# The mixture-of-experts stage of a two-layer decoder: from pairs of tiles in loops to a chain of single tiles

## The chip, the cores and the metric

The kernel runs on 1 core of one Trainium2 chip. The metric is the device time in microseconds. Three runs of the kernel before took 2999.76, 3007.01 and 3005.98 us; the median is 3005.98. One execution was also recorded by the hardware profiler; it took 3002.99 us.

## The reference, cut to what matters

The input is x of 16 x 56 rows of 256 numbers in float32. Two decoder layers follow, each with self-attention, cross-attention over 1500 context rows and a feed-forward part. The last part of the second layer is the only one that the change touches: a mixture of 16 experts with 64 hidden units each, and a shared expert of 256 hidden units.

```python
router_logits = x @ gate_w.T
routing = softmax(router_logits)
topw, sel = top_k(routing, 2);  topw = topw / sum(topw)
combine = zeros((T, E)).at[arange(T)[:, None], sel].set(topw)
hmid = silu(einsum('th,eih->tei', x, w1)) * einsum('th,eih->tei', x, w3)
moe_out = einsum('tei,ehi->th', hmid * combine[:, :, None], w2)
shared = silu(x @ ws_gate.T) * (x @ ws_up.T) @ ws_down.T
shared = sigmoid(x @ shared_gate_w.T) * shared
return moe_out + shared
```

Here x is the layer-normalised row, and the result is added to the row before the norm. The kernel computes all experts for all rows and multiplies by the combine weights, which are zero for all but two experts of a row.

## The kernel before, in words

Each engine has its own program, and they meet at semaphores. A `Step` is a semaphore with a count per index: `wait(eng, step, j)` makes an engine wait until the step is done for tile j. The rows are eight tiles (`NT`) of 112 rows (`R`), and two buffers (`G = 2`) are kept of nearly everything, so a tile j uses buffer j % 2 (`g`). All arithmetic is in float32, which TensorE (PE) does in more than one pass, so one product in the code is two PE instructions in the trace.

The expert stage (functions `tiles` at the end of each engine's program, from line 1036 on PE, 1464 on ACT, 2027 on DVE, and the last loop of `norm` on POOL, line 2117) handles two tiles at a time. A loop runs over three pairs, and the fourth pair stands behind the loop as code of its own. For one pair the work is:

- Norm: DVE takes the statistics (`norm`, lines 1506 and 1510), POOL raises to the power -1/2 in two small instructions (lines 2121 and 2123), DVE normalises (line 1514), PE transposes (`norm_T`, line 502, two transposes a tile into PSUM bank 0), ACT copies the result to `xT` (line 1103). For the next pair this is done by `between`, after the second tile's hidden transposes.
- Router: PE multiplies by `wr` into bank 7 (line 1050), DVE copies the 17 logits (line 2038) and works out maximum, difference, the two largest, their weights and the combine weights (lines 2041 to 2070), ACT does an exponential and a tanh in between (lines 1475, 1476).
- First products (line 1062): 1280 columns for the gate half (w = 0) and 1280 for the other half (w = 1), in six pieces, 24 PE instructions a tile. The 2560 columns lie without a gap over banks 1 to 5, so bank 3 holds the end of one half and the beginning of the other. ACT waits for all of them and takes the tanh of the first half (line 1480). DVE then makes three products over 1280 columns (lines 2077, 2079, 2083). Both tiles of the pair use the same banks, so PE waits for DVE's first product (line 2077) of the first tile before it starts the second tile's first products, and for its second product (line 2079) before the piece in bank 3.
- Hidden transposes (line 1078): ten transposes a tile in three groups of four, four and two, into banks 0, 7 and 0. ACT copies the first and the third group (line 1486), DVE the second (line 2088).
- Output products (`project`, line 514): 20 PE instructions a tile into bank 6, and DVE adds the result to x (`add_rows`, line 1556).

The order on PE is: router of both tiles, first products of both, then for each tile the hidden transposes and the output products, with the next pair's norm transposes between the second tile's hidden transposes and output products. On DVE the order is the same: routing of both tiles, three products of the first tile, copy, three products of the second, the next pair's norm, copy, additions.

The weights are loaded by SP (lines 484 and before) while PE does the output projection of the cross-attention ahead. When all eight tiles are added, SP sends the whole result, 896 KB, in one transfer (line 487).

```python
for w, c, n in ((0, 0, 512), (0, 512, 512), (0, 1024, 256), (1, 0, 256), (1, 256, 512), (1, 768, 512)):
    if (w, c) == (0, 0):
        pe.wait_ge(dve_h.sem, dve_h.done(j - 1) - 2)
```

## Time and profile before

| what | value |
|---|---|
| median of three runs | 3005.98 us (2999.76 to 3007.01) |
| the profiled execution's own time | 3002.99 us |
| its span, from the first to the last instruction | 3001.2 us |
| mean granted PE clock over the span | 0.952 of 2.4 GHz |
| busy PE, DVE, ACT, POOL over the span | 86%, 70%, 60%, 60% |
| DMA over the span | 58.75 MB, 20 GB/s in the mean |

Times of rows are in microseconds from the span's start, durations of one instruction in ns where marked so. A PE row's end is modelled: its matmuls overlap, so that what counts is the distance from one start to the next.
### The profile page before, as it was taken

The numbers are of one execution on the slowest core, as the hardware profiler recorded it, in microseconds if no ns is written. First come the engines' busy times: TensorE is split into PE (matmuls) and PEld (weight loads), VectorE is DVE, ScalarE is ACT, GpSimd is POOL, SyncE is SP. The second block draws the span as 40 slices with busy tenths as digits, with TensorE's granted clock in tenths as the row PEclk, the third lists the DMA queues.
The fourth block names the chain that finished last, engine by engine and source line by source line (L and its number), as shares of the span: only waits on it lengthen the run. The fifth ranks groups of instructions, "written<-read, shape, count | busy, mean of one in ns | idle before, by whom it ended". The sixth has DMA issues, their size and how long they took to land.

```text
span 3001.2 us, 55921 instructions
## 1 busy us (share of the span) xinstructions
PE 2590.0 (86%) x16378; PEld 1649.5 (55%) x16378; DVE 2112.2 (70%) x3082; ACT 1796.4 (60%) x4963; POOL 1811.9 (60%) x979
## 2 busy tenths in 40 slices
PE   6887799998999999999888887788888888888787
PEld 5554555665555556565554676445545545555454
DVE  4444688888888888888878466567777767767543
ACT  3423677776777777777764213377777767777311
POOL 0133578877777778877777122577767767777100
PEclk9887999999999999999998999799999999999799
DMA  3001000000000000000000200000000000000100
GB/s 129 0 0 32 11 21 11 17 18 20 18 20 18 20 20 18 10 20 18 20 9 8 66 8 1 26 17 15 17 14 17 14 14 17 17 12 2 54 0 13
DMA packets 50773, 58.75 MB, mean 20 GB/s; under 512 B 4740, under 2 KB 48200, under 8 KB 49608
## 3 DMA queue, kind: packets, MB, share of 16 engines
q1 hardware_dynamic: 50632, 56.76, 6.3%
q8 instruction: 102, 1.67, 0.2%
q14 instruction: 39, 0.32, 0.0%
HBM read 55.83 MB, written 0.92 MB: 19 GB/s over the span
## 4 chain that ended last, share of the span: by engine, by line
PE 55%; DVE 21%; issue 10%; ACT 9%; POOL 3%; DVEq 1%; DMA 0%; SPq 0%; ACTq 0%; POOLq 0%
PE PS L690 7%; PE PS L630 7%; PE PS L727 6%; PE PS L632 6%; PE PS L631 6%; PE PS L514 4%; DVE big L1655 4%; DVE big L1627 3%; DVE big L1732 3%; PE PS L743 3%; PE PS L1062 3%; DVE big L1643 2%; ACT scrap L1198 2%; PE PS L681 2%; PE PS L828 2%
## 5 line engine op out<-in xcount | busy, mean ns | idle before, releaser
L2161 POOL TENSOR_TENSOR rkr<-ssr,nhalf 125x16 f32<-125x16 f32 x192 | 651.2, 3404 | 212.7 <-DVE ssr L1715 210.8
L2140 POOL TENSOR_TENSOR rkr<-vek,nhalf 125x16 f32<-125x16 f32 x192 | 598.7, 3118 | 16.0
L630 PE MATMUL PS<-w_hi,c_hi 128*125 128x512 f32 x960 | 494.5, 515 | 56.1 <-ACTq L1203 31.0
L1198 ACT ACTIVATE scrap<-PS 125x128 f32<-125x128 f32 x1280 | 354.8, 277 | 147.1 <-PE PS L632 116.6
L1643 DVE TENSOR_TENSOR big<-big 125x896 f32<-125x896 f32 (+1 forms) x352 | 385.2, 1094 | 65.9 <-ACT big L1231 59.9
L1615 DVE TENSOR_REDUCE ssr<-big 125x4 f32<-125x512 f32 x448 | 298.8, 681 | 181.3 <-ACT big L1192 177.8
L1258 ACT ACTIVATE big<-big 125x896 f32<-125x896 f32 (+1 forms) x384 | 363.4, 946 | 98.0 <-POOL big L2154 76.0
L632 PE MATMUL PS<-w_hi,c_lo 128*125 128x512 f32 x960 | 382.2, 398 | 0.0
L631 PE MATMUL PS<-w_lo,c_hi 128*125 128x512 f32 x960 | 381.7, 398 | 0.0
L727 PE MATMUL PS<-big 125*128 125x448 f32 x768 | 337.0, 563 | 34.2 <-ACT big L1258 33.7
L2154 POOL TENSOR_TENSOR big<-big 125x672 f32<-125x672 f32 x192 | 344.2, 1795 | 15.5 <-ACT big L1268 15.5
L1732 DVE TENSOR_TENSOR big<-big 125x224 f32<-125x224 f32 (+2 forms) x384 | 327.6, 856 | 31.9 <-ACT big L1268 31.9
L690 PE MATMUL PS<-big,keyT 128*125 (+2 forms) x768 | 333.2, 557 | 8.5 <-ACT big L1231 8.3
L1192 ACT ACTIVATE big<-PS 125x512 f32<-125x512 f32 x448 | 266.5, 599 | 96.9 <-ACT scrap L1198 73.1
L630 PEld LDWEIGHTS PS<-w_hi,c_hi 128*125 128x125 f32 x960 | 179.4, 187 | 259.1 <-ACT big L1192 100.1
L2137 POOL TENSOR_SCALAR vek<-ssr 125x16 f32<-125x16 f32 x192 | 98.9, 515 | 324.5 <-DVE ssr L1615 279.2
L1198 ACT ACTIVATION_READ_ACCUMULATOR scrap<-PS 125x1 f32 x1280 | 249.7, 195 | 4.7 <-issue 4.7
L1627 DVE TENSOR_TENSOR big<-PS,rkr 125x896 f32<-125x896 f32 x192 | 209.6, 1092 | 30.6 <-PE PS L632 4.4
L727 PEld LDWEIGHTS PS<-big 125*128 125x128 f32 x768 | 139.3, 194 | 159.0 <-issue 90.2
L1231 ACT COPY big<-PS 125x896 f32<-125x896 f32 x192 | 174.6, 909 | 68.6 <-PE PS L690 61.0
L2121 POOL TENSOR_SCALAR lnve<-lnmv 112x1 f32<-112x1 f32 x48 | 10.7, 223 | 335.7 <-DVE lnmv L1510 334.0
L631 PEld LDWEIGHTS PS<-w_lo,c_hi 128*125 128x125 f32 x960 | 181.9, 190 | 42.0 <-issue 34.3
(239 smaller groups left out, 4541.3 us busy)
## 6 DMA issues: line engine op xcount, KB each, us to landing
big<-in_ctxT_dram SPq DMA_DIRECT2D x128, 187.5 KB, 2.4
big<-in_ctx_dram SPq DMA_DIRECT2D x64, 187.5 KB
big<-in_w_dram SPq DMA_DIRECT2D x1, 2560.0 KB, 9.3
big<-in_wq_x_dram SPq DMA_DIRECT2D x1, 2048.0 KB, 8.1
big<-in_wo_x_dram SPq DMA_DIRECT2D x1, 2048.0 KB, 16.8
big<-in_factors_dram SPq DMA_DIRECT2D x1, 2048.0 KB, 8.7
big<-in_w_dram SPq DMA_DIRECT2D x1, 1280.0 KB, 11.1
big<-in_wkT_x_dram SPq DMA_DIRECT2D x1, 1024.0 KB, 10.1
```

Source lines behind the costliest of these rows:

```text
L630: pe.matmul(out, l_hi, r_hi, start=True, stop=False)
L631: pe.matmul(out, l_hi, r_lo, start=False, stop=False)
L632: return pe.matmul(out, l_lo, r_hi, start=False, stop=not more)
L690: ins = pe.matmul(PS[0:n_rows, 2 + m, 0:W], keyT[:, t % 3, m, 0:n_rows], Qall[:, b, m, :], start=True, stop=True)
L727: ins = pe.matmul(PS[:, 4 + m, 0:W], cxn[0:n_rows, t, :], Sall[0:n_rows, t, m * W:(m + 1) * W], start=(t == 0), stop=(t == CT - 1))
L1198: ins = act.activation(scrap[0:CR, :], PS[0:CR, n % 2, h * XD:(h + 1) * XD], ACT.Square, accum_out=ssr[0:CR, t % 2, 4 * n + h:4 * n + h + 1])
L1258: act.activation(p, p, ACT.Exp, scale=scale).then_inc(act_p.sem, 1)
L1643: dve.tensor_tensor(Mx[0:n_rows, :], Mx[0:n_rows, :], Sall[0:n_rows, t, :], ALU.max)\
L1732: dve.tensor_tensor(s, s, Mb[0:n_rows, 0:DIFF[X]], ALU.subtract).then_inc(dve_d.sem, 1)
L2140: pool.tensor_tensor(rkr[0:CR, t % 6, :], vek[0:CR, t % 2, :], nhalf[0:CR, 0:H], ALU.pow)\
L2154: pool.tensor_tensor(s, s, Mb[0:n_rows, DIFF[X]:], ALU.subtract).then_inc(pool_d.sem, 1)
L2161: pool.tensor_tensor(rkr[0:n_rows, t % 6, :], ssr[0:n_rows, t % 2, :], nhalf[0:n_rows, 0:H], ALU.pow)\
```

## The change

The stage becomes a chain of single tiles, written out for all eight tiles on PE, ACT and DVE. PE takes the router and the first products of tile j, then the norm transposes of tile j + 1, then the hidden transposes and output products of tile j - 1. The two halves of the first products lie in banks 1 to 3 and 4 to 6, and PE announces each half, so that ACT can take the tanh of the first half while PE computes the second. The output products go to bank 0, which the norm transposes and two groups of hidden transposes also use. ACT makes all three copies of the hidden transposes. The result leaves in four transfers of two tiles, each when its second tile is added. The routing instructions on DVE (`router` and `combine`, left out here) are the old ones for one tile, without two increments of a semaphore that nobody reads. POOL's program is unchanged.

```diff
-        pe_h, act_th, dve_h, pe_hT, act_hT, dve_hT = (
-            step("pe_h"), step("act_th"), step("dve_h", 3), step("pe_hT"), step("act_hT"), step("dve_hT"))
+        pe_h, act_th, dve_h, pe_hT, act_hT = (
+            step("pe_h", 2), step("act_th"), step("dve_h", 3), step("pe_hT", 3), step("act_hT", 3))
...
-            wait(sp, dve_x, 7 * NT - 1)
-            sp.dma_start(out.rearrange("(j r) c -> r j c", r=R), x[0:R, :, :]).then_inc(sp_out, 16)
-            sp.wait_ge(sp_out, 16)
+            for j in range(1, NT, G):
+                wait(sp, dve_x, 6 * NT + j)
+                sp.dma_start(out.rearrange("(j r) c -> r j c", r=R)[:, j - 1:j + 1], x[0:R, j - 1:j + 1, :]).then_inc(sp_out, 16)
+            sp.wait_ge(sp_out, 16 * NT // G)
...
+            def expert_norm_T(j):
+                wait(pe, dve_xn, 5 * NT + j)
+                wait(pe, act_xT, 5 * NT + j - 1)
+                wait(pe, dve_x, 6 * NT + j - 3)
+                for k in range(KC):
+                    ins = pe.transpose(PS[:, 0, k * R:(k + 1) * R], xn[0:R, j % G, k * P:(k + 1) * P], ident[0:R, 0:R])
+                ins.then_inc(pe_xT.sem, 1)
+            def router(j):
+                wait(pe, act_xT, 5 * NT + j)
+                wait(pe, act_hT, j - 2)
+                for k in range(KC):
+                    ins = pe.matmul(PS[0:R, 7, 0:E + 1], xT[:, j % G, k], wr[:, k, :], start=(k == 0), stop=(k == KC - 1))
+                ins.then_inc(pe_lg.sem, 1)
+            def hidden(j):
+                for w in range(2):
+                    if j:
+                        pe.wait_ge(dve_h.sem, dve_h.done(j - 1) - 2 + w)
+                    for c, n in ((0, 512), (512, 512), (1024, 256)):
                         for k in range(KC):
+                            ins = pe.matmul(PS[0:R, 1 + 3 * w + c // 512, 0:n], xT[:, j % G, k],
+                                            w13[:, k, w, c:c + n], start=(k == 0), stop=(k == KC - 1))
                     ins.then_inc(pe_h.sem, 1)
+            def hidden_T(j):
+                wait(pe, dve_h, j)
+                for n in range(3):
+                    if n == 0:
+                        wait(pe, act_xT, 5 * NT + min(j + 2, NT - 1))
+                        wait(pe, dve_x, 6 * NT + j - 1)
+                    elif n == 1:
+                        wait(pe, dve_lg, min(j + 1, NT - 1))
+                    else:
+                        pe.wait_ge(act_hT.sem, act_hT.done(j) - 2)
+                    for c in range(4 * n, min(4 * n + 4, FA // P)):
+                        ins = pe.transpose(PS[:, 7 if n == 1 else 0, (c % 4) * R:(c % 4 + 1) * R],
+                                           hm[0:R, j % G, c * P:(c + 1) * P], ident[0:R, 0:R])
+                    ins.then_inc(pe_hT.sem, 1)
+            def experts_out(j):
+                wait(pe, act_hT, j)
+                project([hT[:, j % G, c] for c in range(FA // P)], [w2[:, c, :] for c in range(FA // P)], None, 0)
+            expert_norm_T(0)
+            for j in range(NT):
+                router(j)
+                hidden(j)
+                if j + 1 < NT:
+                    expert_norm_T(j + 1)
+                if j:
+                    hidden_T(j - 1)
+                    experts_out(j - 1)
+            hidden_T(NT - 1)
+            experts_out(NT - 1)
...
+            def expert_norm_T(j):
+                wait(act, pe_xT, 5 * NT + j)
+                act.copy(xT[:, j % G], PS[:, 0, 0:KC * R].rearrange("p (k r) -> p k r", k=KC)).then_inc(act_xT.sem, 1)
+            def hidden_T(j):
+                for n in range(3):
+                    act.wait_ge(pe_hT.sem, pe_hT.done(j) - 2 + n)
+                    c = min(4, FA // P - 4 * n)
+                    act.copy(hT[:, j % G, 4 * n:4 * n + c, :],
+                             PS[:, 7 if n == 1 else 0, 0:c * R].rearrange("p (c r) -> p c r", c=c)).then_inc(act_hT.sem, 1)
+            expert_norm_T(0)
+            for j in range(NT):
+                g = j % G
+                wait(act, dve_le, j)
+                act.activation(le[0:R, g, :], le[0:R, g, :], ACT.Exp).then_inc(act_le.sem, 1)
+                act.activation(lg[0:R, g, E:E + 1], lg[0:R, g, E:E + 1], ACT.Tanh, scale=0.5).then_inc(act_le.sem, 1)
+                act.wait_ge(pe_h.sem, pe_h.done(j) - 1)
+                act.activation(th[0:R, g, :], PS[0:R, 1:4, :].rearrange("p a n -> p (a n)")[:, 0:FA], ACT.Tanh,
+                               scale=0.5).then_inc(act_th.sem, 1)
+                if j + 1 < NT:
+                    expert_norm_T(j + 1)
+                if j:
+                    hidden_T(j - 1)
+            hidden_T(NT - 1)
...
+            def expert_norm(j):
+                g = j % G
+                wait(dve, dve_x, 5 * NT + j)
+                dve.bn_stats(lnst[0:R, g, :], x[0:R, j, :]).then_inc(dve_stats.sem, 1)
+                wait(dve, dve_stats, 5 * NT + j)
+                dve.bn_aggr(lnmv[0:R, g, :], lnst[0:R, g, :]).then_inc(dve_aggr.sem, 1)
+                wait(dve, pool_rs, 5 * NT + j)
+                wait(dve, pe_xT, 5 * NT + j - G)
+                dve.tensor_scalar(xn[0:R, g, :], x[0:R, j, :], lnmv[0:R, g, 0:1], lnrs[0:R, g:g + 1],
+                                  ALU.subtract, ALU.mult).then_inc(dve_xn.sem, 1)
...
+            def hidden(j):
+                g = j % G
+                wait(dve, act_th, j)
+                flat_h = hm[0:R, g, :]
+                h1, h3 = (PS[0:R, c:c + 3, :].rearrange("p a n -> p (a n)")[:, 0:FA] for c in (1, 4))
+                dve.scalar_tensor_tensor(flat_h, th[0:R, g, :], 1.0, h1, ALU.add, ALU.mult).then_inc(dve_h.sem, 1)
+                dve.wait_ge(dve_h.sem, dve_h.done(j) - 2)
+                wait(dve, pe_h, j)
+                dve.tensor_tensor(flat_h, flat_h, h3, ALU.mult).then_inc(dve_h.sem, 1)
+                dve.wait_ge(dve_h.sem, dve_h.done(j) - 1)
+                wait(dve, dve_comb, j)
+                blocks = flat_h.rearrange("p (e i) -> p e i", i=FI)
+                dve.tensor_tensor(blocks, blocks, comb[0:R, g, :].unsqueeze(2).broadcast_to([R, EW, FI]), ALU.mult)\
+                   .then_inc(dve_h.sem, 1)
+            def expert_added(j):
+                wait(dve, pe_y, 6 * NT + j)
+                dve.tensor_tensor(x[0:R, j, :], x[0:R, j, :], PS[0:R, 0, 0:D], ALU.add).then_inc(dve_x.sem, 1)
+            expert_norm(0)
+            for j in range(NT):
+                router(j)
+                if j + 1 < NT:
+                    expert_norm(j + 1)
+                combine(j)
+                hidden(j)
+                if j:
+                    expert_added(j - 1)
+            expert_added(NT - 1)
```

## Rows read from the trace of the kernel before

**Rows 1.** Stretches: us, busy PE, PEld, DVE, ACT, POOL, granted clock, DMA share, GB/s

```profile
2834.70:2881.72 47.02, 37.75 (x124) 22.30 (x125) 18.39 (x50) 6.01 (x14) 3.27 (x8) 0.85 0.00 0
2881.72:2918.45 36.73, 30.54 (x121) 18.71 (x120) 16.91 (x44) 5.32 (x12) 1.67 (x4) 1.00 0.00 0
2918.45:2959.84 41.39, 35.20 (x122) 20.73 (x120) 16.90 (x44) 5.32 (x12) 1.68 (x4) 0.88 0.00 0
2959.84:2995.83 35.99, 29.98 (x117) 18.13 (x115) 15.51 (x39) 4.63 (x10) 0.00 (x0) 1.00 0.00 1
2995.83:3001.20 5.37, 0.00 (x0) 0.00 (x0) 0.00 (x0) 0.00 (x0) 0.00 (x0) 0.80 0.57 172
```

**Rows 2.** Chain that ended last, expert stage: start us, us, what

```profile
2840.91 11.01 PE PS L1062 x24
...
2854.76 10.54 PE PS L1062 x24
...
2875.80 6.10 PE PS L514 x20
...
2883.30 8.69 PE PS L1062 x24
...
2914.17 4.46 PE PS L514 x20
...
2931.56 11.84 PE PS L1062 x24
...
2953.89 6.11 PE PS L514 x20
```

**Rows 3.** PE in order of time, second pair: start us, us, instructions, idle before

```profile
2894.82 8.85 PE L1062 MATMUL PS<-big,xT 128*112 128x512 f32 x24 [2.85 <-DVE big L2077]
...
2906.27 4.57 PE L514 MATMUL PS<-big 128*112 128x256 f32 x20 [0.43 <-ACT big L1486]
2910.68 0.93 PE L1078 MATMUL PS<-ident,big 112*128 112x112 f32 x8
2911.85 0.41 PE L1078 MATMUL PS<-ident,big 112*128 112x112 f32 x2 [0.24 <-ACT big L1486]
2912.88 0.38 PE L502 MATMUL PS<-ident,xn 112*128 112x112 f32 x2 [0.62 <-DVE xn L1514]
2913.79 0.38 PE L502 MATMUL PS<-ident,xn 112*128 112x112 f32 x2 [0.53 <-ACT xT L1103]
...
2919.47 0.57 PE L1050 MATMUL PS<-big,xT 128*112 128x17 f32 x4 [0.54 <-DVE big L2038]
2919.88 5.39 PE L1062 MATMUL PS<-big,xT 128*112 128x512 f32 x16
```

**Rows 4.** ACT and DVE in order of time, second pair

```profile
2905.02 1.48 DVE L2077 SCALAR_TENSOR_TENSOR big<-big,PS 112x1280 f32<-112x1280 f32 x1
...
2911.26 0.53 ACT L1486 COPY big<-PS 128x448 f32<-128x448 f32 x1 [5.04 <-PE PS L1078]
...
2912.29 0.35 ACT L1486 COPY big<-PS 128x224 f32<-128x224 f32 x1 [0.50 <-PE PS L1078]
```

**Rows 5.** End of the stage in order of time; then DMA issues: KB, us to landing

```profile
2990.80 4.54 PE L514 MATMUL PS<-big 128*112 128x256 f32 x20 [0.48 <-ACT big L1486]
...
2995.83 0.35 SPq L487 DMA_DIRECT2D out_dram<-x  x1
...
big<-in_ctxT_dram SPq DMA_DIRECT2D x128, 187.5 KB, 2.4
...
out_dram<-x SPq DMA_DIRECT2D x1, 896.0 KB, 4.9
...
bk_x<-in_wop_x_dram SPq DMA_DIRECT2D x1, 128.0 KB, 3.1
```

**Rows 6.** Longest stop of ACT for issue; products of a PE stage without loop

```profile
ACT scrap L1198 <- issue: 4.7, 1, 4.7
...
L1009 PE MATMUL PS<-big 128*64 128x136 f32 x64 | 5.7, 327 | 0.7 <-ACT big L1448 0.7
```

More of the change, by code:

```diff
@@ L1089, in _ @@
-            norm_T(range(G), 5 * NT)
-            with loop(pe, 0, NT // G - 1) as i:
-                tiles(i, True)
-            tiles(NT // G - 1, False)
+            def hidden_T(j):
[12 more added lines that the diff above has]
+                    ins.then_inc(pe_hT.sem, 1)
@@ L1461, in _ @@
             cross_attention(1)
-            def tiles(i, more):
-                js = [i * G + g for g in range(G)]
-                def between():
-                    if more:
-                        norm_T([j + G for j in js], 5 * NT)
-                for g, j in enumerate(js):
-                    wait(act, dve_le, j)
-                    act.activation(le[0:R, g, :], le[0:R, g, :], ACT.Exp).then_inc(act_le.sem, 1)
-                    act.activation(lg[0:R, g, E:E + 1], lg[0:R, g, E:E + 1], ACT.Tanh, scale=0.5).then_inc(act_le.sem, 1)
-                for g, j in enumerate(js):
-                    wait(act, pe_h, j)
-                    act.activation(th[0:R, g, :], PS[0:R, 1:4, :].rearrange("p a n -> p (a n)")[:, 0:FA], ACT.Tanh,
-                                   scale=0.5).then_inc(act_th.sem, 1)
-                for g, j in enumerate(js):
-                    for n in (0, 2):
-                        wait(act, pe_hT, j * 3 + n)
-                        c = min(4, FA // P - 4 * n)
-                        act.copy(hT[:, g, 4 * n:4 * n + c, :], PS[:, 0, 0:c * R].rearrange("p (c r) -> p c r", c=c))\
-                           .then_inc(act_hT.sem, 1)
-                between()
@@ L1490, in _ @@
-            norm_T(range(G), 5 * NT)
-            with loop(act, 0, NT // G - 1) as i:
-                tiles(i, True)
-            tiles(NT // G - 1, False)
+            def expert_norm_T(j):
[7 more added lines that the diff above has]
+                             PS[:, 7 if n == 1 else 0, 0:c * R].rearrange("p (c r) -> p c r", c=c)).then_inc(act_hT.sem, 1)
@@ L2091, in _ @@
-            norm(range(G), 5 * NT, 6 * NT)
-            with loop(dve, 0, NT // G - 1) as i:
-                tiles(i, True)
-            tiles(NT // G - 1, False)
+            def expert_norm(j):
[8 more added lines that the diff above has]
+                                  ALU.subtract, ALU.mult).then_inc(dve_xn.sem, 1)
@@ new lines, in router @@
+            def router(j):
+                g = j % G
+                wait(dve, pe_lg, j)
+                dve.tensor_copy(lg[0:R, g, :], PS[0:R, 7, 0:E + 1]).then_inc(dve_lg.sem, 1)
+                wait(dve, dve_lg, j)
+                dve.tensor_reduce(lm[0:R, g, :], lg[0:R, g, 0:E], AX.X, ALU.max).then_inc(dve_lm.sem, 1)
+                wait(dve, dve_lm, j)
+                dve.tensor_scalar(le[0:R, g, :], lg[0:R, g, 0:E], lm[0:R, g, :], None, ALU.subtract)\
+                   .then_inc(dve_le.sem, 1)
@@ new lines, in hidden @@
+            def hidden(j):
+                g = j % G
+                wait(dve, act_th, j)
[10 more added lines that the diff above has]
+                   .then_inc(dve_h.sem, 1)
```

125 lines of the change are left out of this document (23 added, 102 removed).

## The prediction, made before the changed kernel ran

> **What bounds the kernel now.** I first cut the span into stretches, since the change touches only the end of the program. The expert stage with the output transfer runs from 2834.70 to 3001.20 us of the span [rows 1]: 166.5 us, 5.5% of 3001.2, and all else stays as it is. The four pairs of tiles take 47.02 (with the lead-in), 36.73, 41.39 and 35.99 us, then come 5.37 us in which only the output moves. Within a pair PE is busy for 30 to 38 us, DVE for at most 18.4, ACT 6 and POOL 3.3. So PE sets the pace, and the question is what its idle time and its clock cost.
>
> Next I read the chain of waits of the stage [rows 2]. A tile's 24 first products (line 1062) take 8.69 us at the upper clock, its 20 output products (L514) 4.46. The other rows of this group are the same instructions at the lower of the two clock levels for part of the time: 11.01 us for the first tile, later 10.54, 11.84, and twice 6.1 us for the output products. Against 8.85 for a second tile at the upper clock [rows 3] and 4.46, the four later ones lose 1.69, 2.99, 1.64 and 1.65, 7.97 us in all, about 2.0 for each fall of the clock.
>
> The third view is PE in order of time in the second pair, whose mean clock was 1.00 [rows 1, 3]. Two things separate a pair from its pure work: between the first products of the two tiles PE waits 2.85 us for the tanh and for DVE's first product, because both tiles use the same banks; and after each tile's first products come transposes with waits for copies.
>
> **The change, part by part.** Per tile, in the new order, PE issues: router, first products, transposes of the next tile's normalised x, transposes of the previous tile's hidden rows, previous tile's output products. I cost that cycle from starts to starts of the second pair.
> - Router to first products: 2919.88 - 2919.47 = 0.41 us. First products 8.69 [rows 2, 3].
> - Norm transposes with the ACT copy that must free bank 0: 2913.79 - 2912.88 = 0.91 [rows 3].
> - Hidden transposes until the output products may start: they begin at 2910.68 and the first copy ends at 2911.26 + 0.53 = 2911.79. The middle copy, which DVE makes today, is now ACT's, between the other two: 0.53 more, to 2912.34 with gaps. The last two transposes start at 2911.85 with a copy from 2912.29 of 0.35; it now runs from about 2912.35 to 2912.70, and PE follows at 2912.75. That is 2.07 us [rows 3, 4].
> - Output products to the next work: 2910.68 - 2906.27 = 4.41 [rows 3].
>
> The cycle is 0.41 + 8.69 + 0.91 + 2.07 + 4.41 = 16.49 us per tile, against 36.73 / 2 = 18.37 now.
>
> The wait of 2.85 goes, because tile j+1's first products come after 6.5 us of tile j-1's transposes and output products, while tanh and DVE products (1.24 + 3 x 1.5) of tile j run. The two halves in banks 1 to 3 and 4 to 6 let the tanh of the first half run under PE's second half. ACT and DVE read banks beside a working PE already today at unchanged price: DVE's 1.48 at 2905.02 lies in PE's transposes and output products [rows 3, 4]. DVE needs 16.91 / 2 = 8.5 us per tile and ACT 5.32 / 2 + 0.53 = 3.2, both below 16.49 [rows 1, 4], so neither becomes late. Norm statistics, POOL's two small instructions and the routing chain of tile j stand on DVE ahead of its products, but PE needs those only in the next cycle, so they have over 10 us to spare. POOL's loop is unchanged. The new waits on bank 0 (PE for DVE's addition of tile j-2) are met a whole cycle ahead: the addition follows the output products, then PE has 9.1 us of router and first products before it writes bank 0. Nothing else is queued behind them. The dropped beats on DVE and the new order of the 512/512/256 pieces cost nothing that I can see.
>
> The lead-in falls from 2840.91 - 2834.70 = 6.21 us [rows 1, 2] by one norm transpose (0.91) and one router (at least 0.57 as in the second pair) [rows 3] to 4.73.
>
> Sum from 2834.70 to the issue of the last transfer: lead-in 4.73; first tile 11.01, at the lower clock as now, since the pause before it remains; norm step 0.91; six cycles 98.94; the eighth tile without norm step 15.58; its own transposes 2.07; output products, addition and issue 2995.83 - 2990.80 = 5.03 [rows 5]. Together 138.3, against 161.1 now (2995.83 - 2834.70): 22.9 us less.
>
> **The output.** SP now waits four times and sends 224 KB each; the first three transfers lie beside later tiles, and if that cover were gone each would cost 2 to 3 us. The last one is on the path. 896 KB land in 4.9 us today, and the transfers nearest in size need 2.4 (187.5 KB) and 3.1 (128 KB) [rows 5]. On the line between 2.4 and 4.9, 224 KB need 2.5: 2.4 us saved; bounds 0 (if it stayed 4.9) and 2.5.
>
> **Code without loops.** The loops of pairs on PE, ACT and DVE become straight code of eight tiles; POOL keeps its loop. The trace does not show this stage's code arriving that way. Nearest rows: one stop for issue of 4.7 us on ACT, and none in PE's already unrolled 64 products of L1009, whose idle time of 0.7 is all ACT's [rows 6]. I take 0, as L1009 is the same engine in the same form, and keep 4.7 as the bound above.
>
> **The clock.** In 11 stretches today PE stops or only transposes: 4 pauses of 2.85 between the tiles (2 were followed by a fall, 10.54 and 11.84); 4 stretches of hidden transposes (no fall: 4.57 for the products behind each, one row of four alike); 3 longer ones of hidden and norm transposes, 3.4 us (2 falls, the 6.1s) [rows 2, 3]. The change leaves no pause of the first kind and seven or eight stretches of 2.1 to 3.0 us of transposes, nearest to the second kind, none of which fell. I take one fall, 2.0 us; bounds none and seven.
>
> Total: 22.9 + 2.4 - 2.0 = 23.3 us. The profiled execution took 3002.99 us for its span of 3001.2; the sum gives it 2979.7. The median of the three runs shown, 3005.98, lies 3.0 above it, so I forecast 3005.98 - 23.3 = 2982.7, say 2983.
>
> **Rivals.** *The clock falls at every tile.* If a stretch of transposes acts as the pause does, there are seven falls of 2.0 us instead of one: 23.3 - 12 = 11.3 us gained, 2994.7. For it: 2 of 3 longer stretches fell. Against: none of the 4 shorter ones, and the new ones are 3.0 at most. The Trainium skill (TensorE: Matmul & The Clock Gate, Part 4) says that the upper clock does not engage for transposes; by that rule the seven stretches would count as pauses and this rival would hold. The trace agrees only in part, with 2 falls behind 7 stretches of transposes. I give it 0.15.
>
> *Straight code arrives late (the slower side).* If PE stood for its next code once per tile at the price of ACT's stop, 8 x 4.7 = 37.6 us against a gain of 25.3 without falls: 12.3 slower, 3018.3. It decides from six stops on (25.3 / 4.7 = 5.4). For it: the bound's row exists, and no loop keeps the code any more [rows 6]. Against: L1009. Chance 0.03.
>
> *The overlap does not come about.* If the engines' orders make PE wait in each tile for DVE's second and third product after all (3.0 us, plus 0.2 of handover), eight tiles cost 8 x 3.2 = 25.6 more, and the gain is gone: 3006. For it: DVE works in order, with 2 us of routing and the norm ahead of the products. Against: the diff puts the previous tile's 6.5 us of PE work in between, and PE needs the products only a cycle later. With a few code stops that also eat the gain: 0.05.
>
> **How the numbers follow.** The forecast, with none to three falls, has 0.75 (the last 0.02 are unnamed). About 0.3% (9 us) is what a measurement of this kernel can tell from no change. Both the forecast and the first rival gain more than that, so faster 0.92, same 0.05, slower 0.03. Range: the best case is no fall and no lower clock in the first tile (2.3 more): 27.6, or 2978; the lowest run of before lies 6.2 under the median, so 2972. Above I go to the first rival, 2995.
>
> **What would show it.** Right: the first products of a tile start every 16.5 us at the upper clock; no idle of 2.85 before L1062's successor; PE's idle between two tiles only the waits for ACT's copies (about 0.5, 0.25, 0.5); the stage some 140 us to the last transfer; that transfer lands in about 2.5 us. Wrong: idle of PE put down to issue or to DVE's products; output products of 6 us in most tiles; a landing near 4.9; or a cycle above 17.5 us at the upper clock.

## The result and the profile after

The changed kernel took 2967.28 us (median of 4 runs, 2959.22 to 2978.39) against 3002.87 for the kernel before (4 runs, 2998.26 to 3007.01): a ratio of 0.9885 [0.9854, 0.9917], or 35.6 us less. The forecast was 2983 with a range of 2972 to 2995, so the direction was right; the gain was 12.3 us larger than the 23.3 forecast, and the time lies 4.7 us below the range.

First the page: the span, and the busy time of each engine.

```profile
span 2957.4 us, 55715 instructions
...
PE 2570.5 (87%) x16378; PEld 1641.8 (56%) x16378; DVE 2108.3 (71%) x3074; ACT 1798.5 (61%) x4971; POOL 1812.7 (61%) x979
```

The profiled execution took 2959.22 us, 43.8 less than that of before. Where did they go? I put one mark in both traces, the end of DVE's last addition ahead of the expert stage (before 2834.85, after 2818.97). From the mark to the end of the span it is 166.35 us before and 138.4 after: 27.9 less. The other 15.9 lie *ahead* of the mark, where no line was changed. The two parts need two explanations.

**The stage.** Windows of the changed kernel, columns as in [rows 1]: lead-in with the first tile, one of six tiles of the steady cycle, the eighth tile's first products with the seventh's rest, the eighth tile's own transposes and output products, and the last transfer.

```profile
2818.98:2833.65 14.67, 11.52 (x33) 5.58 (x33) 6.16 (x22) 2.23 (x5) 1.59 (x4) 0.88 0.00 0
...
2850.01:2866.29 16.28, 15.12 (x62) 9.36 (x60) 8.01 (x21) 3.20 (x7) 0.79 (x2) 1.00 0.00 0
...
2931.39:2947.57 16.18, 14.90 (x60) 9.01 (x58) 7.60 (x19) 2.86 (x6) 0.00 (x0) 1.00 0.05 15
2947.57:2954.67 7.10, 5.94 (x30) 4.40 (x30) 0.42 (x1) 1.31 (x3) 0.00 (x0) 1.00 0.00 0
2954.67:2957.40 2.73, 0.00 (x0) 0.00 (x0) 0.00 (x0) 0.00 (x0) 0.00 (x0) 1.00 0.29 84
```

Two things are to be seen. PE is busy for 15.1 of 16.28 us, where a pair had it busy for 30 to 38 of 36 to 47 [rows 1]. And the granted clock is 1.00 in every stretch behind the first tile. The chain of waits says the same of single groups (start, us, what); compare the 10.54, 11.84 and twice 6.1 of [rows 2]:

```profile
2822.65 10.37 PE PS L1061 x24
2834.21 8.68 PE PS L1061 x24
2845.61 4.57 PE PS L515 x20
...
2949.61 4.58 PE PS L515 x20
```

One cycle of PE in order of time, to be laid beside [rows 3]:

```profile
2850.01 0.47 PE L1051 MATMUL PS<-big,xT 128*112 128x17 f32 x4
2850.34 8.83 PE L1061 MATMUL PS<-big,xT 128*112 128x512 f32 x24
2859.00 0.36 PE L1043 MATMUL PS<-ident,xn 112*128 112x112 f32 x2
2859.84 0.96 PE L1077 MATMUL PS<-ident,big 112*128 112x112 f32 x8 [0.48 <-issue]
2861.04 0.41 PE L1077 MATMUL PS<-ident,big 112*128 112x112 f32 x2 [0.24 <-ACT big L1477]
2861.88 4.57 PE L515 MATMUL PS<-big 128*112 128x256 f32 x20 [0.43 <-ACT big L1477]
2866.29 0.47 PE L1051 MATMUL PS<-big,xT 128*112 128x17 f32 x4
```

The idle of 2.85 us is gone. What is left is three short waits, 0.48 + 0.24 + 0.43 us. The view names the first one "issue", yet it stands exactly where PE's next transposes wait for ACT's copy out of bank 0, which starts at 2859.39 and takes 0.34 in ACT's timeline: a wait whose releaser the view did not find, not a wait for code. Over the whole stage these are PE's three largest waits (us in all, times, longest):

```profile
PE PS L515 <- ACT big L1477: 3.5, 8, 0.4
PE PS L1077 <- issue: 2.9, 6, 0.5
PE PS L1043 <- issue: 2.9, 1, 2.9
```

Before, one wait alone, that for DVE's first product, came to 11.5 us over four pairs:

```profile
PE PS L1062 <- DVE big L2077: 11.5, 4, 2.9
```

In the changed kernel the 2.9 of L1043 is the pause ahead of the first tile: DVE and POOL compute the first norm, and PE has no other work. The output needs 2.3 us from issue to landing instead of 4.9 [rows 5]:

```profile
out_dram<-x SPq DMA_DIRECT2D x4, 224.0 KB, 2.3
```

**Ahead of the stage.** The first product that spreads a maximum over all partitions in the first cross-attention (`mdiag,ones`, L743 before, L744 after) is a second mark, since it is the same instruction in both. It starts at 361.82 us before and at 351.51 after: 10.3 of the 15.9 us are gained ahead of it, in code that is the same. The granted clock (third column from the right) of one stretch there, before:

```profile
40.00:80.00 40.00, 35.85 (x251) 22.54 (x251) 18.70 (x40) 11.13 (x26) 3.36 (x8) 0.79 0.00 0
```

and after:

```profile
40.00:80.00 40.00, 34.88 (x300) 24.42 (x299) 20.79 (x42) 14.26 (x34) 3.35 (x8) 0.91 0.00 0
```

At the higher mean clock PE got through 300 instructions in these 40 us instead of 251. The remaining 5.6 us lie between this second mark and the stage. The experiments ask which of this belongs to the change.

### The profile page after: what moved, and what is told of

Read it like the earlier page. It is cut to its first block, busy times and chain, and to the rows that moved or that the text cites. A ratio compares the mean times of both kernels' runs of the same rounds, so it can differ in the third digit from the quotient of the medians.

```text
span 2957.4 us, 55715 instructions
## 1 busy us (share of the span) xinstructions
PE 2570.5 (87%) x16378; PEld 1641.8 (56%) x16378; DVE 2108.3 (71%) x3074; ACT 1798.5 (61%) x4971; POOL 1812.7 (61%) x979
## 4 chain that ended last, share of the span: by engine, by line
PE 55%; DVE 21%; issue 11%; ACT 9%; POOL 3%; DVEq 1%; DMA 0%; SPq 0%; ACTq 0%; POOLq 0%
PE PS L691 7%; PE PS L631 6%; PE PS L728 6%; PE PS L633 5%; PE PS L632 5%; PE PS L515 5%; DVE big L1655 4%; DVE big L1627 4%; DVE big L1732 3%; PE PS L744 3%; DVE big L1643 3%; PE PS L1061 2%; ACT scrap L1202 2%; PE PS L682 2%; PE PS L829 2%
## 5 line engine op out<-in xcount | busy, mean ns | idle before, releaser
L2165 POOL TENSOR_TENSOR big<-big 125x672 f32<-125x672 f32 x192 | 344.7, 1797 | 14.7 <-ACT big L1272 14.7
L633 PEld LDWEIGHTS PS<-w_hi,c_lo 128*125 128x125 f32 x960 | 179.3, 187 | 45.6
```

The lines of the kernel that those rows point to most:

```text
L633: return pe.matmul(out, l_lo, r_hi, start=False, stop=not more)
L2165: pool.tensor_tensor(s, s, Mb[0:n_rows, DIFF[X]:], ALU.subtract).then_inc(pool_d.sem, 1)
```

## The experiments

My theory of the stage: PE sets the pace; its pause goes because other tiles' work stands in its place, and its clock stays up because no pause is left. Rivals: the split banks alone do it; the code without loops does it; the transfers do it. For the stretch ahead: chance of the clock, or the one instruction that the dropped step `dve_hT` takes out of the start of DVE's program (each step gives one credit there), which moves all of DVE's code by one instruction.

Two figures are given for each run: the timed ratio, and "the stage", from the mark to the end of its profiled span. Six profiles with the old stage unchanged, or only unrolled, have 162.9 to 167.8 us, 164.5 on average. Each ratio is against runs of the kernel before in the same job, called the partner.

### Both kernels again

**The kernel before, unchanged, as a second copy.**

> The kernel before once more, to see how much of it differs from one execution to the next where nothing is changed. Theory A (the work ahead of the expert stage differs between executions only by where the PE clock falls): its profile's stretch ahead of the stage (to the last addition of the output projection before it) lies anywhere between about 2815 and 2845 us, not at 2834.85 again, and the granted clock of the first 360 us explains it; the ratio of the timed runs is 1.000 with an interval of about 0.003 on either side. Theory B (the changed kernel's other code sits differently and so its earlier stages are faster for good): the stretch stays at 2835 within 3 us.

3006.55 us, ratio 0.9984 [0.9966, 1.0001], stage 163.2, mark at 2843.04 instead of 2834.85. Two copies of one program differ by 4 us in the median, and their profiles by 8 us ahead of the stage: the three runs I had predicted from (2999.76 to 3007.01) show too little of this spread. Over the jobs here the kernel before ran from 2982 to 3023 us. The mark moved, as theory A said, but not through the first 360 us: the first spreading product starts at 359.65, earlier than the 361.82 of the first profile.

**The changed kernel again.**

> The changed kernel once more. Theory A: the stage from the last addition ahead of it to the end takes 138 us again within 4 us, the stretch ahead of it is nearer to that of the kernel before than 2818.98 was (2820 to 2840 us), and the gain over five rounds comes nearer to the stage's own 28 us (ratio about 0.9905). Theory B: the stretch ahead stays near 2819 and the gain stays at 35 to 44 us (ratio 0.9855 to 0.988).

2973.88 us, ratio 0.9878 [0.9856, 0.9900], stage 136.7, mark at 2834.31. So the stage gains as much as before, and the mark stands where the old kernel's first profile has it, as theory A said; the ratio, however, is theory B's. Its stretch from 40 to 80 us, same columns:

```profile
40.00:80.00 40.00, 35.85 (x252) 22.52 (x250) 18.89 (x41) 11.14 (x26) 3.35 (x8) 0.79 0.00 0
```

0.79 with the changed code: the change does not fix the 0.91 above. Nor is it shown to be luck. In the 14 profiles of these kernels this stretch has 0.91 in five of the seven with the chain of single tiles (with one transfer, with the spare credit, without overlap and interleaved as well) and in none of the seven with the old order. Whether the chain's program makes it more likely, or chance did it, stays open.

### The parts of the change

**One transfer instead of four, everything else changed.**

```diff
-            for j in range(1, NT, G):
-                wait(sp, dve_x, 6 * NT + j)
-                sp.dma_start(out.rearrange("(j r) c -> r j c", r=R)[:, j - 1:j + 1], x[0:R, j - 1:j + 1, :]).then_inc(sp_out, 16)
-            sp.wait_ge(sp_out, 16 * NT // G)
+            wait(sp, dve_x, 7 * NT - 1)
+            sp.dma_start(out.rearrange("(j r) c -> r j c", r=R), x[0:R, :, :]).then_inc(sp_out, 16)
+            sp.wait_ge(sp_out, 16)
```

> The changed kernel with the result in one transfer of 896 KB after the last tile, as before. If the last transfer's size sets the end, the stretch from its issue to the end is 5.4 us instead of 2.7 and the time 2.6 us (0.09%) longer than the changed kernel's; everything ahead of the issue is the same. If four transfers disturbed the tiles beside them, the tiles get shorter than 16.28 us, and the time is the same or shorter.

2973.68 us, ratio 0.9870 [0.9845, 0.9896]. In the profile the transfer is issued at 2961.70 and the span ends at 2967.0, 5.3 us later against 2.73 with four transfers, and it lands in 4.9:

```profile
out_dram<-x SPq DMA_DIRECT2D x1, 896.0 KB, 4.9
```

So the profile shows the 2.6 us; the timed runs can't, their interval is 15 us wide. A cycle takes 16.27 us here, so the four transfers do not disturb the tiles beside them.

**The old stage, with the loops of pairs on PE, ACT and DVE written out.**

```diff
-            with loop(pe, 0, NT // G - 1) as i:
+            for i in range(NT // G - 1):
...
-            with loop(act, 0, NT // G - 1) as i:
+            for i in range(NT // G - 1):
...
-            with loop(dve, 0, NT // G - 1) as i:
+            for i in range(NT // G - 1):
```

> The kernel before with the loops of the expert stage on PE, ACT and DVE written out for the three pairs; order, banks and transfer as before. If straight code costs nothing and gives nothing (what the forecast assumed), the pairs stay at 36.7 us at the upper clock and the time is that of before within 0.2%. If the loops' turns cost, each of two turns gives up to 1 us. If late code costs, idle time for issue of 1 to 5 us shows in the stage. Theory B would show here too: the stretch ahead of the stage moves to about 2819 us.

3005.59 us, ratio 0.9977 [0.9958, 0.9997], stage 162.9 against 163.2 of the unchanged copy in the same job. Straight code neither costs nor gives anything that shows in this stage. The Trainium skill (Runtime: NRT & Kernel Launch, section Instruction fetch mechanics) says that kernels prefer full unrolling where possible, because a taken branch can make an engine wait for its code; the 0.3 us here show no such gain.

**The new chain, with the old banks for the products** (one packed region in banks 1 to 5, one signal when both halves are done, output in bank 6):

```diff
-            step("pe_h", 2), step("act_th"), step("dve_h", 3), step("pe_hT", 3), step("act_hT", 3))
+            step("pe_h"), step("act_th"), step("dve_h", 3), step("pe_hT", 3), step("act_hT", 3))
...
-                act.wait_ge(pe_h.sem, pe_h.done(j) - 1)
+                wait(act, pe_h, j)
...
```

> The changed kernel with the old layout of the first products (2560 columns without a gap in banks 1 to 5, one signal after both halves, output products in bank 6): the chain of single tiles alone. Theory of the forecast (the gain comes from the order: tile j-1's transposes and output products lie between two tiles' first products): the cycle stays at 16.28 us, the stage at 138 to 139 us, the time as the changed kernel's within 0.1%. Rival (the halves in separate banks carry it: without them tanh and two DVE products stand between two tiles): the cycle grows by up to 2.85 us a tile, the stage by up to 20 us.

2981.84 us, ratio 0.9934 [0.9909, 0.9958], stage 148.0: neither the 138 to 139 of the forecast's theory nor the up to 20 us more of the rival. PE's order of time in a cycle:

```profile
2895.58 0.47 PE L1051 MATMUL PS<-big,xT 128*112 128x17 f32 x4
2895.91 8.83 PE L1063 MATMUL PS<-big,xT 128*112 128x512 f32 x24
2904.57 0.36 PE L1043 MATMUL PS<-ident,xn 112*128 112x112 f32 x2
2906.34 0.96 PE L1080 MATMUL PS<-ident,big 112*128 112x112 f32 x8 [1.42 <-issue]
...
2912.79 0.47 PE L1051 MATMUL PS<-big,xT 128*112 128x17 f32 x4
```

The cycle is 2912.79 - 2895.58 = 17.21 us, 0.93 above 16.28, and all of it is in the wait ahead of the hidden transposes, 1.42 for 0.48. ACT's timeline says why:

```profile
2904.77 1.24 ACT L1490 ACTIVATE big<-PS 112x1280 f32<-112x1280 f32 x1 [7.66 <-PE PS L1063]
2905.90 0.34 ACT L1473 COPY xT<-PS 128x224 f32<-128x224 f32 x1
```

ACT takes its work in the order of its program. With one signal the tanh starts only behind both halves, and the copy that frees bank 0 stands behind the tanh. With split halves the tanh runs under the second half and is out of the way. That is what the split is worth in the chain. Of the 148.0 - 138.4 = 9.6 us, 6.6 are this wait (six cycles and the norm step behind the first tile, 0.93 to 0.95 each), 0.7 a like wait in the eighth tile, 0.9 the start of the second tile's first products, where PE waits 0.72 for DVE's first product on the shared banks, and 1.4 the lower clock in the first tile. The pause of 2.85 comes back only as this one 0.72.

**The split alone, in the old pairs and loops** (halves in banks 1 to 3 and 4 to 6, output moved to bank 7; the change's waits for the two halves; DVE adds the first tile of a pair before it copies for the second).

> The kernel before, pairs and loops kept, with the halves in banks 1 to 3 and 4 to 6 and a signal for each; the output products go to bank 7, so the router waits for the second tile's addition and the second tile's middle transposes for the first's. The pause of 2.85 us between the two tiles' first products should vanish (tanh and DVE's first product lie under the second half): 4 x 2.85 = 11.4 us, less about 4 x 1 us for the new waits on bank 7. Forecast's theory: a pair takes 34.5 to 35.5 us at the upper clock and the stage is 6 to 14 us shorter than before (152 to 160 us), since fewer clock falls follow; the chain's 138 are not reached. Rival (the split carries the gain): the stage reaches 140 to 145 us.

2987.44 us, ratio 0.9966 [0.9945, 0.9986], stage 156.5, 8.0 under the old stage's 164.5. PE in order of time:

```profile
2881.89 17.42 PE L1058 MATMUL PS<-big,xT 128*112 128x512 f32 x48
...
2905.58 0.55 PE L1074 MATMUL PS<-ident,big 112*128 112x112 f32 x4
2908.89 0.80 PE L1074 MATMUL PS<-ident,big 112*128 112x112 f32 x6 [2.76 <-DVE x L1551]
...
2911.61 5.85 PE L514 MATMUL PS<-big 128*112 128x256 f32 x20
```

Here the two tiles' 48 products run without the pause of 2.85. But the eight banks are then full: bank 7 is shared by the output and one group of transposes, so PE waits 2.76 us for DVE's addition, and a pause moved is a pause kept; the 5.85 behind it is the lower clock again (5.74 to 5.90 in the three pairs that have this pause).

**The chain without its overlap** (each tile's own transposes and output products behind its first products; DVE adds at once; PE's waits are adapted).

```diff
-                if j:
-                    hidden_T(j - 1)
-                    experts_out(j - 1)
-            hidden_T(NT - 1)
-            experts_out(NT - 1)
+                hidden_T(j)
+                experts_out(j)
...
```

> The changed kernel with an overlap of nought: each tile's hidden transposes and output products follow its own first products, all else as changed. Theory of the forecast (the overlap carries the gain): PE waits after each tile's first products for DVE's second and third product, 3.0 us and a handover, of which the next tile's norm transposes cover little; a tile takes 18.5 to 19.5 us at the upper clock, the stage is 18 to 27 us longer than 138 us (156 to 165), more if the clock falls in the pauses, and the time comes to 0.996 to 1.000 of before. Rival (single tiles and separate banks are enough, DVE's products are covered by other work): the stage stays below 145 us.

3004.37 us, ratio 1.0006 [0.9990, 1.0022]: the gain is gone. The stage is 176.1, above the 156 to 165 that I had expected for a clock that stays up. It is 11.6 us longer than the old stage's average, so that the equal time is a coincidence: the stretch ahead was then some 10 us shorter than in the runs of before, and its mark, at 2826.67, agrees. PE in order of time, two tiles:

```profile
2867.03 2.27 PE L1077 MATMUL PS<-ident,big 112*128 112x112 f32 x10 [2.98 <-DVE big L2083]
2869.73 6.47 PE L515 MATMUL PS<-big 128*112 128x256 f32 x20 [0.43 <-ACT big L1474]
...
2888.36 0.98 PE L1077 MATMUL PS<-ident,big 112*128 112x112 f32 x8 [2.98 <-DVE big L2083]
...
2890.43 6.26 PE L515 MATMUL PS<-big 128*112 128x256 f32 x20 [0.43 <-ACT big L1474]
```

and its waits in the stage:

```profile
PE PS L1077 <- DVE big L2083: 24.0, 8, 3.2
```

The waits for DVE come to 24.0 us, the 3.0 a tile that the third rival had priced. What that rival left out is the clock: behind each of the eight pauses the 20 output products take 7.30, 6.47, five times 6.26 and 6.03 us instead of 4.57, together 14.5 us more. These 38.5 us are close to the 176.1 - 138.4 = 37.7 measured; the sum leaves out the waits of 0.48, which fall away, and a first tile that is 1.0 slower. So a pause of 3.0 us costs 4.8 here.

### The stretch ahead of the stage

**The changed kernel with a spare credit**, so that DVE's code stands where it stood before.

```diff
             step("pe_h", 2), step("act_th"), step("dve_h", 3), step("pe_hT", 3), step("act_hT", 3))
+        step("dve_spare")
```

> The changed kernel with one more step that nobody waits for, so that DVE begins with one more credit instruction, as many as in the kernel before. Theory C (dropping one semaphore moves all of DVE's code by one instruction, and its code arrives at other places): DVE's stop for issue at line 1627, 4.2 to 4.5 us in three profiles of the old order, comes back in place of 1.6 to 1.8 us at L1643, the stretch ahead of the stage gets 3 to 10 us longer, and the gain against before falls from 37 to about 28 us (ratio 0.991); the stage stays at 138 us. Theory A (chance alone): ratio 0.9875 again and stops of 1.6 to 1.8 us.

**The kernel before, with that one credit given by SP**, so that DVE's code stands one instruction earlier.

```diff
             step("pe_h"), step("act_th"), step("dve_h", 3), step("pe_hT"), step("act_hT"), step("dve_hT"))
+        by_engine["sp"].append(by_engine["dve"].pop())
```

> The kernel before with the credit of its last DVE step given by SP instead of DVE, so that DVE's code stands one instruction earlier, as in the changed kernel; nothing else differs. Theory C: the 4.3 us stop at L1627 gives way to one below 2 us, and the time falls by 3 to 10 us (ratio 0.9967 to 0.999); the expert stage stays at 164 to 167 us. Theory A: ratio 1.000 within 0.002 and the stop stays.

The spare credit: 2971.76 us, ratio 0.9897 [0.9864, 0.9929], stage 140.0. The moved credit: 2985.61, ratio 0.9962 [0.9943, 0.9980], stage 163.5, so 11.4 us faster by the ratio with the old stage. DVE's longest stop for issue, before:

```profile
DVE big L1627 <- issue: 4.3, 1, 4.3
```

after:

```profile
DVE big L1643 <- issue: 1.8, 1, 1.8
```

With the spare credit it is the 4.3 us again (at L1628, the same line in a file that is one line longer), with the credit moved 1.6 us at L1644. The stop goes with the placement in all profiles: 1.6 to 1.9 us in the seven with DVE's code one instruction earlier, 4.2 to 4.5 in the five with it in its old place.

Up to here the theory "the shifted code gets rid of a stop on the chain" looked likely: the stop came and went as it said, and the moved credit gained. The spare credit's interval, though, holds the ratios of both theories. Two more copies of the kernel before put it to the test: two credits moved, and one added.

> Kernel of before, with the credits of two of DVE's semaphores given by SP, so that DVE's code stands two instructions earlier than in before (one earlier in the run with one credit moved). My theory (stops for code lie at fixed places of the code, and where they fall in the first cross-attention decides whether they cost): DVE's longest stop is not the 4.3 us before the product at L1627 but one of 1 to 2 us on a neighbouring instruction, and the time is some 3 to 6 us under before at the same mean granted clock of TensorE, as with one credit moved. Rival (copies of one program differ by a few us whatever is in them, and one credit moved was such a copy): the 4.3 us may go, but the time at the same mean clock is within 1.5 us of before.

> Kernel of before with one credit more at DVE's start, so that its code stands one instruction later than in before. My theory: DVE's stop in the first cross-attention is still one of some 4 us, on an instruction that the chain passes through, or larger, and the time is that of before within 1.5 us at the same mean clock. Rival (any other copy is faster than the one of before by a few us): 3 us or more under before at the same mean clock.

Two moved: 3007.01 us, ratio 1.0028 [1.0007, 1.0048]. The stop is on the neighbour and short, as forecast (another one, at L1617, has 1.7),

```profile
DVE big L1645 <- issue: 1.6, 1, 1.6
```

and the kernel is not faster but slower. One added: 2993.23, ratio 0.9984 [0.9966, 1.0002]; here the long stop is gone too (DVE's longest is 2.0 us, at another line), and nothing is gained. So the theory fell: whether DVE has that stop does not by itself decide the time.

What does go with the time is the mean granted clock, which every run reports beside its span. Over the 130 runs of the five kernels with the old stage and of their partners in the same jobs, a common slope, with a level of its own for each kernel and each job's partner, gives 2.3 us of span for each 0.001 of mean clock. At equal clock the kernels stand against their partners so: unchanged copy -1.6 us, unrolled -3.5, one credit moved -5.5, two moved +2.1, one added -0.7, each with a standard error of 1.3 to 1.4. So even the unrolled kernel, whose stage gains 0.3, and the unchanged copy stand a little under their partners. Of the 11.2 us between the means of one credit moved and its partner, about half is clock.

One thing is the same in all seven profiles with DVE's code moved up by one: in the last round of the first cross-attention's loop, the stretch from the spreading of the maxima to that of the sums is 25.1 to 25.4 us. In the other rounds it is 24.9 or 25.0 in every kernel. Before:

```profile
1541.41 1.67 PE L743 MATMUL PS<-mdiag,ones 128*128 128x448 f32 x4
1569.08 1.66 PE L743 MATMUL PS<-mdiag,ones 128*128 128x448 f32 x4
```

27.7 us; after:

```profile
1529.33 1.66 PE L744 MATMUL PS<-mdiag,ones 128*128 128x448 f32 x4
1554.68 1.66 PE L744 MATMUL PS<-mdiag,ones 128*128 128x448 f32 x4
```

25.4. In the seven profiles with the code elsewhere it is 26.0 to 27.9; in the five above 27 the clock fell in it. The 14 rounds ahead take either 83.6 us or some 85.5, the longer ones where PE's clock fell in them: 5 of 14 before, 8 in its unchanged copy, 4 after, 8 in the second copy of after, 9 with two credits moved. No kernel owns a pattern of these.

The clock accounts for most of the place of the mark. For each profile I added up, from the start to the mark, the time multiplied by one minus the granted clock. The first profiles had a mean clock of 0.954 and 0.958 there, which makes 129.7 us before and 117.8 after, 11.9 less, beside the 15.9 by which the marks differ. Over the 14 profiles the mark moves by 0.9 us with each us of this sum (correlation 0.90). But the second copies of both kernels had the same 0.953 and 133.1 us, and their marks still lie 8.7 us apart. At an equal sum, the seven profiles with DVE's code one instruction earlier are 6.1 us earlier than the six with it in its old place or one later, with a standard error of 1.9. So there are two parts, a difference of clock and one at equal clock.

### A version that goes further

The chain leaves three waits for copies in each cycle, 1.15 us, and the transposes themselves. **The transposes between the pieces of the first products**: the norm transposes behind the first half, the hidden ones between the pieces of the second half, and on ACT the norm copy ahead of the tanh.

```diff
-                hidden(j)
+                hidden(j, 0, ((0, 512), (512, 512), (1024, 256)), True)
                 if j + 1 < NT:
                     expert_norm_T(j + 1)
+                hidden(j, 1, ((0, 512),), False)
+                if j:
+                    hidden_T(j - 1, (0, 1))
+                hidden(j, 1, ((512, 512),), False)
+                if j:
+                    hidden_T(j - 1, (2,))
+                hidden(j, 1, ((1024, 256),), True)
                 if j:
-                    hidden_T(j - 1)
                     experts_out(j - 1)
...
```

> The changed kernel with PE's transposes put between pieces of the second half of the first products, so that ACT's copies run under products: next tile's norm transposes after the first half, the previous tile's hidden transposes after the first piece (two groups) and the second piece (last group) of the second half, its output products after the third piece. The cycle of 16.28 us holds about 1.2 us of PE waiting for copies (0.48, 0.24, 0.43) and tails of transposes. If those waits are what is left, the cycle falls to 14.7 to 15.2 us, the stage to 128 to 132 us and the time to 7 to 10 us below the changed kernel's. If ACT or DVE, working in order, now come late (the tanh stands behind the norm copy, the hidden copies behind the tanh), the cycle stays at 16 us or grows, and PE's idle time is put down to ACT's copies or DVE's products.

2955.33 us (5 runs), ratio 0.9834 [0.9815, 0.9854], stage 128.6. It is faster than the kernel before, and its stage is 8 to 11 us shorter than in the profiles of the changed kernel and of its copy with a spare credit (136.7 to 140.0); the changed kernel itself did not run in this job. A cycle:

```profile
2847.50 0.47 PE L1051 MATMUL PS<-big,xT 128*112 128x17 f32 x4
2847.83 4.53 PE L1060 MATMUL PS<-big,xT 128*112 128x512 f32 x12
2852.19 0.36 PE L1043 MATMUL PS<-ident,xn 112*128 112x112 f32 x2
...
2854.11 0.93 PE L1077 MATMUL PS<-ident,big 112*128 112x112 f32 x8
2854.88 1.88 PE L1060 MATMUL PS<-big,xT 128*112 128x512 f32 x4
...
2857.66 4.48 PE L515 MATMUL PS<-big 128*112 128x256 f32 x20
2861.97 0.47 PE L1051 MATMUL PS<-big,xT 128*112 128x17 f32 x4
```

14.47 us, and no line, the three left out here included, has an idle time behind it: every copy is met while PE multiplies. That is 1.81 less than 16.28. It is also less than the 14.7 to 15.2 expected: only 1.15 of it are the waits that could be seen. The other 0.66 come from PE's work following more closely, 0.4 around the hidden transposes, 0.16 around the norm transposes and 0.1 behind the output products (4.31 us from their start to the next work instead of 4.41).

## Why the prediction was right in kind and short in size

**The cycle.** Forecast 16.49 us, measured 16.28. By its terms, from starts to starts: router 0.41, measured 0.33; first products 8.69, 8.66; norm step 0.91, 0.84; hidden transposes 2.07, 2.04; output products 4.41, 4.41. PE's idle times of 0.48, 0.24 and 0.43 are the "0.5, 0.25, 0.5" of the text. The pause of 2.85 went, as said, because of the work put in between. That it needs the overlap is shown by the run without it (3.0 us of pause in each tile); that the split banks are not what removes it in the chain is shown by the run with the old banks, where it comes back once, as 0.72 us. The split's part, 0.93 us a cycle, came through ACT's order, which the prediction had not seen.

**Lead-in and ends.** Lead-in 4.73, measured 2822.49 - 2818.98 = 3.51, since before the change two routers took 1.9 us at the lower clock, and the one that is left takes 0.41 at the upper; first tile 11.01, measured 10.37, with less time at the lower clock; other copies with the chain had 8.67 to 11.6 there, so this term is chance within 3 us. The eighth tile took 16.18, not 15.58: PE then waited 0.60 us for DVE's addition on bank 0, the wait that the text held to be met a whole cycle ahead. To the issue of the last transfer: 138.3, measured 2954.67 - 2818.98 = 135.7. The last transfer: 2.5, measured 2.3 to its landing, and 2.6 us less to the end by the run with one transfer.

**Code without loops.** Taken at 0, and 0.3 us in the run that unrolled the old stage. The stop of 4.7 [rows 6] did not come to PE.

**The clock: a mis-sized term.** "I take one fall, 2.0 us" was wrong by one: there was none behind the first tile, neither in the profile shown nor in the four other copies of the chain that keep these transposes together (all output products at 4.57). With that the first rival (a fall at every tile) is out. The Trainium skill (TensorE: Matmul & The Clock Gate, Part 4) says that the upper clock does not engage for transposes; here the granted clock was 1.00 through six stretches of 2.9 us with 12 transposes and waits of at most 0.48 us, so for stretches like these the measurement decides against reading the rule as "transposes bring the clock down". What sets these stretches apart stays open. Without the overlap, eight of eight pauses of about 3 us were followed by slow products; but in the six profiles of the old order 12 of 24 pauses of 2.85 to 2.94 were, and 11 of the 15 stretches of hidden and norm transposes of 3.4 us in loops. In the chain with the old banks none of six stretches of 3.8 us was.

These terms together: the stage was forecast at 166.5 - 23.3 = 143.2 us and measured at 138.4 and 136.7 in two copies. In the first, 2.6 of the 4.8 us between them lie ahead of the last transfer's issue, 2.0 are the fall that did not come and 0.2 the transfer. Against the old stage's average of 164.5 the gain is about 26 to 28 us, against 25.3 forecast without a fall and 23.3 with one.

**The step that failed: "all else stays as it is".** It stands in the first paragraph, and it was wrong by 8 to 10 us of the 35.6. No line ahead of the stage changed, but all the code there was laid anew, and the time of that stretch is not a constant: the mark stands at 2829.9 to 2843.0 in six profiles with DVE's code where it was, or one instruction later, at 2816.1 to 2843.2 in seven with it one earlier (means 2837.2 and 2827.4, with scatters of 5 and 9 us within the groups), and at 2848.8 in the one with it two earlier. A good part of this is the clock, by the sums above. At equal clock some 6 us go with the code that stands one instruction earlier, about 1 of them in the last round of the loop (25.1 to 25.4 us against 26.0 and 26.5 where the clock did not fall either). But the cause stays open. Six of those seven profiles also have the chain, and the chain's profiles have the higher clock from 40 to 80 us more often, so that the placement and the change are hardly told apart there. And the timed runs do not follow one rule: at equal clock one credit moved gained 5.5 us, two moved lost 2.1, and an unchanged copy gained 1.6. The stop of 4.3 us does not decide it by itself; it went away in two copies that gained nothing.

**The range.** Its lower end took the best case of the stage (27.6 us) and 6.2 us of spread from three runs of one job. The best case of the stage is what came. The spread was too small: the same kernel before was seen from 2982 to 3023 us over all jobs, and two copies of it differ by 4 us in the median. With such rows the range would have reached to about 2960, by my estimate.

**The other rivals.** Code that arrives late did not show in PE's waits. The overlap came about; where it is taken out, its forecast of "the gain is gone" is what the chip gave (ratio 1.0006), but by luck: the pause of 3.0 us was right, the lower clock, 1.8 us a tile, was left out, and the stretch ahead of the stage made up for it.

## What to carry to other kernels

When an engine that sets the pace waits once per tile for a chain of other engines, put a neighbouring tile's work into that place, and price the pause with the clock that it can cost: here 3.0 us of idle cost 4.8 where all eight pauses were followed by the lower clock. Look next at the engine that works in order beside it: a copy that stands behind a tanh held PE 0.93 us longer in each cycle, and transposes put between the pieces of long products brought another 1.81. Of a change at the end of a program do not take the rest as a constant: ask how far two copies of the same program lie apart, and let the range hold that.

## What the runs showed of the hardware that was not expected

- Moving one engine's code by a single instruction changes which instruction it stops at (4.2 to 4.5 us at one line in five profiles, 1.6 to 1.9 at its neighbour in seven), and two moves of one instruction each did not add up: -5.5 us and then +2.1 at equal clock.
- Without overlap, a pause of about 3.0 us on PE was followed by the lower clock in eight tiles of eight, but pauses of 2.85 to 2.94 in the old order only in 12 of 24. In the chain, 12 transposes a tile with waits of up to 0.48 us between them were followed by it in none.
- Most of the spread between runs is TensorE's clock: 2.3 us of a span of 3000 for each 0.001 of its mean, and the same code had 0.79 and 0.91 in the same 40 us of two executions.
